# Three passes for batch 0 and difference passes of three batches moved last, in a graph-convolution kernel

**Profile.** How to read it: one execution, slowest core, us unless ns; L and a number is a source line. 1 busy time by engine, 2 the same in 40 slices (tenths; PEclk the granted TensorE clock), 3 DMA queues, 4 the chain that set the end, 5 groups by cost and what they waited for, 6 DMA issues and landing times.

```text
span 266.1 us, 3998 instructions; the slowest of 8 cores (263.1 to 266.1 us)
## 1 busy us (share of the span) xinstructions
PE 215.0 (81%) x1016; PEld 144.2 (54%) x1016; DVE 206.3 (78%) x464; ACT 153.9 (58%) x214; POOL 149.4 (56%) x100
## 2 busy tenths in 40 slices
PE   0008588978887765699989998999999989999994
PEld 0002245544554221237455666788878868888883
DVE  1688999789998877983896798899986286865945
ACT  2036888889998877953054666892256163744400
POOL 4015787847775876799880129000089854565552
PEclk9999999999999999999999999999999999999999
DMA  7999999999999999999700700000012442331412
GB/s 180 308 310 365 331 343 350 276 321 346 329 354 330 330 283 339 335 332 330 230 9 3 237 0 2 1 1 2 0 39 79 160 119 75 122 121 42 148 49 79
DMA packets 17078, 50.65 MB, mean 190 GB/s; under 512 B 1824, under 2 KB 3744, under 8 KB 16928
## 3 DMA queue, kind: packets, MB, share of 16 engines
q1 hardware_dynamic: 17056, 50.40, 57.3%
HBM read 46.20 MB, written 4.19 MB: 189 GB/s over the span
## 4 chain that ended last, share of the span: by engine, by line
PE 40%; DMA 32%; DVE 8%; issue 6%; ACT 5%; POOL 5%; SPq 2%; DVEq 0%; ACTq 0%; POOLq 0%
DMA stream<-x 30%; PE ps L1162 19%; PE ps L1176 5%; PE ps L1079 5%; ACT stream L495 4%; POOL xres L475 2%; PE ps L996 2%; DMA xres<-x 2%; SPq L371 2%; PE ps L1044 2%; PE ps L1056 1%; DVE masked L816 1%; POOL total L472 1%; PE ps L993 1%; PE ps L1109 1%
## 5 line engine op out<-in xcount | busy, mean ns | idle before, releaser
L695 DVE BATCH_NORM_STATS2 stats<-stream 128x6 f32<-128x512 f32 x128 | 84.7, 678 | 20.2 <-DMA stream<-x 19.8
L430 POOL TENSOR_TENSOR node_sums<-node_sums,stream 128x1024 f32<-128x1024 f32 x26 | 61.4, 2361 | 22.6 <-ACT stream L495 21.9
L996 PE MATMUL ps<-stream,ident_r 128*128 128x512 f32 x112 | 53.9, 606 | 20.3 <-ACT stream L495 20.3
L495 ACT ACTIVATE stream<-stream,shift,rstd 128x1024 f32<-128x1024 f32 x54 | 63.9, 1230 | 6.7 <-DVE shift L685 5.7
L996 PEld LDWEIGHTS ps<-stream,ident_r 128*128 128x128 f32 x112 | 19.2, 189 | 49.5 <-issue 49.4
L472 POOL TENSOR_TENSOR total<-total,columns 128x512 f32<-128x512 f32 x13 | 19.0, 1464 | 19.8 <-DVE total L927 19.8
L996 PE MATMUL ps<-own,ident_r 128*128 128x512 f32 x16 | 9.6, 731 | 22.7 <-ACT own L495 22.7
L1162 PE MATMUL ps<-w_high,h_digits 128*128 128x512 f32 x112 | 27.5, 389 | 0.0
L1162 PE MATMUL ps<-w_diff,h_digits 128*128 128x512 f32 x112 | 27.5, 389 | 0.0
L1162 PE MATMUL ps<-w_low,h_digits 128*128 128x512 f32 x104 | 25.7, 391 | 0.9 <-DVE h_digits L873 0.8
L924 DVE TENSOR_TENSOR first<-first,ps 128x512 f32<-128x512 f32 x13 | 8.9, 683 | 19.9 <-POOL xres L475 11.5
(11 more groups left out here) (123 smaller groups left out, 365.8 us busy)
## 6 DMA issues: line engine op xcount, KB each, us to landing
stream<-x SPq DMA_DIRECT2D x64, 512.0 KB, 16.5
xres<-x SPq DMA_DIRECT2D x8, 512.0 KB, 4.4
out<-xres SPq DMA_DIRECT2D x15, 256.0 KB, 2.0
thresholds<-edges SPq DMA_DIRECT2D x2, 896.0 KB, 19.7
thresholds<-edges SPq DMA_DIRECT2D x2, 768.0 KB, 21.1
thresholds<-edges SPq DMA_DIRECT2D x2, 640.0 KB, 18.9
stream<-diagonals SPq DMA_DIRECT2D x1, 1024.0 KB, 17.7
thresholds<-edges SPq DMA_DIRECT2D x2, 512.0 KB, 16.4
```

The lines of the kernel that those rows point to most:

```text
L430: pool.tensor_tensor(hsum[:, :], hsum[:, :], h_of(p, 0), ALU.add).then_inc(s_pool_sum, 1)
L495: act.activation(h_of(p, b), xin[:, p % XPAIRS, b, :], ACT.Relu, bias=shift[:, n:n + 1], scale=rstd[:, n:n + 1]).then_inc(s_h, 1)
L695: return dve.bn_stats(stats[:, t % 2, c // 2, 6 * f:6 * f + 6], xin[:, p % XPAIRS, b, half(f)])
L996: return pe.matmul(ps[:, f, :], ident[:, :], h_of(p, b)[:, half(f)], start=p == 0, stop=True, skip_group_check=True)
```

**Old kernel.**

| what | before |
|---|---|
| time, median of 3 runs | 267.63 us (267.13 to 268.26) |
| the profiled execution's own time | 268.33 us |
| span of its slowest core, and of the others | 266.1 us (263.1 to 266.1) |
| TensorE matmuls busy | 215.0 us, 81% of the span, 1016 of them |
| VectorE busy | 206.3 us, 78% |
| ScalarE busy | 153.9 us, 58% |
| GpSimd busy | 149.4 us, 56% |
| mean granted TensorE clock of the slowest core | 1.000 |
| 200 to 215 us: TensorE, VectorE, GpSimd busy | 15.00, 6.48, 11.28 us |
| 230 to 260 us: TensorE, VectorE, GpSimd busy | 30.00, 19.73, 16.40 us |

**Computes.**

```python
def _L0_gnn_ref(x, weight, bias, gumbel):
    N, B, T = (1024, 16, 128)
    xp = jnp.transpose(x, (2, 0, 1))
    n = xp.shape[0]
    x_avg = xp.mean(axis=1)
    x_norm = x_avg / jnp.maximum(jnp.linalg.norm(x_avg, axis=-1, keepdims=True), 1e-12)
    sim = (x_norm @ x_norm.T + 1.0) * 0.5
    sim_flat = sim.reshape(-1)
    score0 = sim_flat + gumbel[:, 0]
    score1 = 1.0 - sim_flat + gumbel[:, 1]
    adj = (score0 > score1).astype(xp.dtype).reshape(n, n)
    adj_sym = jnp.clip(adj + adj.T, 0.0, 1.0)
    nmask = jnp.clip(adj_sym + jnp.eye(n, dtype=xp.dtype), 0.0, 1.0)
    common = nmask @ nmask.T
    max_common = common.max()
    valid = adj_sym * (common > 1.0).astype(xp.dtype) > 0
    struct = jnp.where(valid, common / max_common * common, 0.0)
    W = adj * struct
    deg = W.sum(axis=0)
    dinv = jnp.where(deg > 0, deg ** (-0.5), 0.0)
    Wn = dinv[:, None] * W * dinv[None, :]
    xw = jnp.einsum('nbt,to->nbo', xp, weight)
    out = jnp.einsum('sd,sbt->dbt', Wn, xw) + bias
    return jnp.transpose(out, (1, 2, 0))
h = jnp.maximum(_layernorm(x, axis=-1), 0.0)      # x is (64, 128, 1024)
x = x + _L0_gnn_ref(h, adj, L0_gnn_bias, L0_gnn_gumbel)
```

**Change tried.** Batch 0 gets the same three products as the others. The products of the first three batches (DEFERRED = 3) are run as passes over both halves in the order of PASSES, with the three difference passes last, each pass into its own pair of banks. The high products are copied into tiles that are kept until the difference passes are done (`whole_sums` and the two rows of `raised`), the low ones are added as they come, and the difference ones are subtracted later (`take_diff`). Batch 1 is scaled and cut in four pieces. On VectorE the difference digits of a batch are formed in a call of their own, and the order of its work in the first three batches is new. The bias additions on ScalarE have new places. In the x stream the last four pairs are groups of their own in place of the last two, and a group's first small step comes ahead of the next group's first statistics.

```diff
-    GROUPS = [*([p, p + 1] for p in range(0, PAIRS - 2, 2)), [PAIRS - 2], [PAIRS - 1]]
+    SINGLES = 4
+    GROUPS = [*([p, p + 1] for p in range(0, PAIRS - SINGLES, 2)), *([p] for p in range(PAIRS - SINGLES, PAIRS))]
     LAST = len(GROUPS) - 1
+    FIRST_SINGLE = LAST + 1 - SINGLES
...
+        DEFERRED = 3
+        HIGH_BANKS, LOW_BANKS, DIFF_BANKS = ((0, 2), (7, 6), (0, 2)), ((1, 3), (4, 5), (1, 3)), ((7, 6), (0, 2), (4, 5))
+        PASSES = ((0, "high"), (1, "high"), (0, "low"), (1, "low"), (2, "high"), (2, "low"), (0, "diff"), (1, "diff"),
+                  (2, "diff"))
+
+        def pass_count(n, kind, f):
+            return 2 * PASSES.index((n, kind)) + f + 1
...
+        def sums_of(n, f):
+
+            return (whole_sums, raised[:, 0, :], raised[:, 1, :])[n][:, half(f)]
...
             def due(t, done):
-                if t == LAST - 2:
-                    return {1: [LAST - 1], 3: [LAST]}.get(done, [])
-                return [t + 1] if done == 2 and t < LAST - 2 else []
+                if t >= FIRST_SINGLE:
+                    return [t + 2] if done == 1 and t + 2 <= LAST else []
+                if t == FIRST_SINGLE - 1:
+                    return {1: [t + 1], 3: [t + 2]}.get(done, [])
+                return [t + 1] if done == 2 else []
...
-            scale_h(1)
+            scale_piece(0)
+            scale_piece(1)
+            high_piece(0)
+            scale_piece(2)
+            high_piece(1)
+            scale_piece(3)
+            high_piece(2)
+            high_piece(3)
...
+            act.wait_ge(s_high, 2)
+            keep_high(0)
             scale_h(2)
+            keep_high(1)
+            whole_high_h(2)
             add_bias(0)
-            act.wait_ge(s_cut, PIECES + 1)
-            high_h(1)
-            for n in range(OWN):
-                if n:
-                    add_bias(n)
-                for f in range(2):
-                    g = 2 * n + f
-                    if n == 0:
-                        act.wait_ge(s_prod, product_count(g, 0))
-                        act.activation(whole_sums[:, half(g)], ps[:, PRODUCT_BANKS[g][0], :], ACT.Copy, scale=1.0 / BASE
-                                       ).then_inc(s_total, 1)
-                        continue
-                    if g == 2 * OWN - 1:
-                        continue
+            scale_h(3)
+            add_bias(1)
+            keep_high(2)
+            add_bias(2)
+            whole_high_h(3)
+            scale_h(4)
+            for g in range(2 * DEFERRED, 2 * OWN):
+                n, f = divmod(g, 2)
+                if g < 2 * OWN - 1:
                     act.wait_ge(s_prod, product_count(g, product_order(g).index(0)))
-                    if g >= 4:
-                        act.wait_ge(s_second, g - 3)
+                    if g >= 2 * DEFERRED + 2:
+                        act.wait_ge(s_total, g - 1)
                     act.activation(first[:, g % 2, :], ps[:, PRODUCT_BANKS[g % 2][0], :], ACT.Copy,
                                    scale=(BASE + 1.0) / BASE ** 2).then_inc(s_first, 1)
-                    if f == (1 if n == 1 else 0) and n + 1 < OWN:
-                        act.wait_ge(s_cut, PIECES + n + 1)
-                        high_h(n + 1)
-                        if n >= 1 and n + 2 < OWN:
-                            scale_h(n + 2)
+                if f == 0:
+                    if n + 1 < OWN:
+                        whole_high_h(n + 1)
+                    if n + 2 < OWN:
+                        scale_h(n + 2)
+                    add_bias(n)
 
...
+                if waiting:
+                    stage, of = waiting.pop(0)
+                    stage(of)
...
                 if t == LAST:
 
-                    own_stages = [(stage, t) for stage in STAGES]
-                    waiting = [own_stages[0], waiting[0], own_stages[1], waiting[1], *own_stages[2:]]
+                    waiting = [(aggregate, t), waiting[0], *((stage, t) for stage in STAGES[1:])]
                 for stage, of in waiting:
                     stage(of)
...
+            def low_half(n, f):
+                dve.wait_ge(s_cut, PIECES * n + PIECES // 2 * (f + 1))
+                low_h(n, half(f))
+
+            def cut_second(p):
+                dve.wait_ge(s_scaled_h, p + 1)
+                cut(1, piece(p))
+
+            low_half(0, 0)
+            cut_second(0)
+            low_half(0, 1)
+            cut_second(1)
+            low_digit(VECTOR_LOW[0])
+            cut_second(2)
+            cut_second(3)
+            for i in VECTOR_LOW[1:]:
                 low_digit(i)
+            low_half(1, 0)
+            low_half(1, 1)
 
             def cut_all(n):
-                dve.wait_ge(s_scaled_h, n)
+                dve.wait_ge(s_scaled_h, PIECES + n - 1)
+                dve.wait_ge(s_h_high, high_count(n - 2))
+                dve.wait_ge(s_h_diff, n - 1)
+                cut(n, slice(0, N))
...
+            def whole_low_h(n):
+                dve.wait_ge(s_cut, high_count(n))
+                dve.wait_ge(*pass_done(n - 2, "low"))
+                low_h(n, slice(0, N))
...
+            def whole_diff_h(n):
+                dve.wait_ge(s_h_low, low_count(n))
                 if n >= 2:
-                    dve.wait_ge(s_h_high, PIECES + n - 1)
-                    dve.wait_ge(*batch_done(n - 2))
-                cut(n, slice(0, N))
-
-            def lower_digits(n):
-                dve.wait_ge(s_cut, PIECES + n)
-                low_h(n, slice(0, N))
-                dve.wait_ge(s_h_low, n + 2)
+                    dve.wait_ge(*pass_done(n - 2, "diff"))
                 diff_h(n, slice(0, N))
 
+            def add_low(n):
+
+                for f in range(2):
+                    dve.wait_ge(s_prod, pass_count(n, "low", f))
+                    dve.wait_ge(s_first, 2 * n + f + 1)
+                    dve.scalar_tensor_tensor(out=sums_of(n, f), in0=ps[:, LOW_BANKS[n][f], :], scalar=(BASE + 1.0) / BASE,
+                                             in1=sums_of(n, f), op0=ALU.mult, op1=ALU.add).then_inc(s_summed, 1)
+
+            def take_diff(n, f):
+
+                dve.wait_ge(s_prod, pass_count(n, "diff", f))
+                dve.wait_ge(s_summed, 2 * n + f + 1)
+                dve.tensor_tensor(sums_of(n, f), sums_of(n, f), ps[:, DIFF_BANKS[n][f], :], ALU.subtract
+                                  ).then_inc(s_total, 1)
+
             def combine(g):
 
-                n, f = divmod(g, 2)
-                low, _, diff = PRODUCT_BANKS[g % 2][1], None, PRODUCT_BANKS[g % 2][2]
-                if g >= 4:
+                low, diff = PRODUCT_BANKS[g % 2][1:]
+                if g >= 2 * DEFERRED + 2:
                     dve.wait_ge(s_y, g - 1)
                 dve.wait_ge(s_prod, product_count(g, 2))
-                dve.wait_ge(s_first, g - 1)
+                dve.wait_ge(s_first, g + 1)
                 dve.tensor_tensor(first[:, g % 2, :], first[:, g % 2, :], ps[:, diff, :], ALU.subtract
                                   ).then_inc(s_second, 1)
-                dve.wait_ge(s_second, g - 1)
+                dve.wait_ge(s_second, g + 1 - 2 * DEFERRED)
                 dve.scalar_tensor_tensor(out=total[:, g % 2, :], in0=ps[:, low, :], scalar=(BASE + 1.0) / BASE,
                                          in1=first[:, g % 2, :], op0=ALU.mult, op1=ALU.add).then_inc(s_total, 1)
 
-            cut_all(1)
-            lower_digits(1)
+            whole_diff_h(0)
+            cut_all(2)
+            whole_low_h(2)
+            add_low(0)
             for i in range(C):
                 difference(i)
-            cut_all(2)
-            lower_digits(2)
-            combine(2)
-            combine(3)
-            for n in range(2, OWN):
-                if n == 2:
-                    cut_all(n + 1)
-                    lower_digits(n + 1)
+            whole_diff_h(1)
+            add_low(1)
+            whole_diff_h(2)
+            add_low(2)
+            cut_all(3)
+            whole_low_h(3)
+            take_diff(0, 0)
+            take_diff(0, 1)
+            take_diff(1, 0)
+            take_diff(1, 1)
+            whole_diff_h(3)
+            take_diff(2, 0)
+            take_diff(2, 1)
+            for n in range(DEFERRED, OWN):
                 combine(2 * n)
                 if n + 1 < OWN:
-                    if n > 2:
-                        cut_all(n + 1)
-                        lower_digits(n + 1)
+                    cut_all(n + 1)
+                    whole_low_h(n + 1)
+                    whole_diff_h(n + 1)
                     combine(2 * n + 1)
...
+            def product(g, place):
+                n = g // 2
+                k = product_order(g)[place]
                 which, w_digit, s_digit = digits[k]
-                in_parts = halves[0] == 2 * OWN - 1 and place == 2
+                if g % 2 == 0:
+                    pe.wait_ge(s_digit, (high_count(n), low_count(n), n + 1)[k])
+                if g < 2 * DEFERRED + 2:
+
```

(121 more changed lines are left out.)

**Forecast.** TensorE was taken to set the end of the product stage; 267.6 - 4.6 + 0.4 + 5.5 - 0.5 = 268.4 us, stated as 268.2 because shorter waits seemed a little likelier, range 265.2 to 270.4.

**Effect.** Change in run time: +0.29%.

The changed kernel takes 267.95 us (median of 20 runs, 267.22 to 269.43); the kernel before took 267.19 us beside it (20 runs). The ratio is 1.0029, 95% interval 1.0015 to 1.0043: slower by some 0.8 us. One of the five runs of the kernel with six column products left out fell into a slower state of the chip (282.32 us, with a granted clock of 0.83 to 0.93 on the cores of one die), and its time further down is the median of the other four.

What follows compares the result with a forecast made beforehand.

Steps and rivals of the forecast that it cites:

- the first wait: Product stage: TensorE idles before the tenth half's products, waiting for the eighth half's combination, 219.1 to 224.6 us, 5.5 us.
- Sixteen matmuls and the old wait for batch 4's low digit off, 4.6 us: Product stage on TensorE: batch 0 drops from 64 to 48 matmuls, 3.7 us, and the old 0.9 us wait goes.
- Batch 1's difference digit 0.4 us late: Product stage: VectorE gives batch 1's difference digit about 0.4 us late, added to the time.
- GpSimd starts late, and x, bias, copy and combination follow in a chain to the tenth half: Output work: GpSimd starts about 202.2 us, not 193.7; batch 3's x lands 221.4; TensorE idles 5.5 us.
- Afterwards nothing more is lost: Product stage after the idle: GpSimd, 2.8 us a half, outruns TensorE, 5.5 us a half; no further loss.
- The last sums of the x stream 0.5 us sooner: First stage: statistics of pairs 28 and 29 aggregated sooner, so the last sums are ready some 0.5 us earlier.
- The strongest way to the other side: Batch 3's load of x lands early enough to leave only 2.5 us of TensorE idle: about 265.3 us.

**Why the prediction was right, and where its terms were off.**

The forecast was 268.2 us and no difference over 0.5%; measured were 267.95 us beside 267.19 us for the kernel before, 0.29% slower. The number was near in part by luck: the first wait was taken 1.8 us too long, and the low clock behind it, which the forecast put at nothing, took 1.8 us on average.

- **The main cause.** The matmuls that the change saves are given back by TensorE waiting for work that stands behind GpSimd's backlog. The product stage, from the first product to the last half-width run, took 90.43 us before (mean of eight cores) and 91.32 us after; with six of GpSimd's column products left out, and nothing else changed, it took 85.43 us and the kernel 262.60 us, 2.0% under the kernel before. So the passes are worth 5.0 us, and GpSimd's backlog takes 5.9 us back. The place that sets the size is the start of the eleventh half's products, which need the low digit of batch 5; VectorE forms it only behind a combination that waits for GpSimd's seventh half. With the column products left out they started 54.6 us after the first product, in the changed kernel at 60.5 us on average. With the bias addition of batch 3 moved back, or the first wait filled with matmuls, the seventh half was out at 54.3 us and they started at 60.0 and 60.1 us; with batch 0's difference products subtracted sooner it was out at 52.3 us and they started at 58.1 us. So some 5.5 of the 5.9 us are fixed there, and the first wait and the low clock mostly fill time that would be lost anyway.
- **Sixteen matmuls and the old wait for batch 4's low digit off, 4.6 us.** Right in kind; 5.0 us measured (90.43 - 85.43, the stage before the change less the stage without GpSimd's column products).
- **Batch 1's difference digit 0.4 us late.** Missed: in the changed kernel the three difference passes ran as one piece of 48 matmuls in 11.04 us without a wait.
- **GpSimd starts late, and x, bias, copy and combination follow in a chain to the tenth half.** Right in every link: the trace after shows 4.99 us of ScalarE at the load, 5.80 us of VectorE at the copy, 3.71 us of TensorE at the combination. The forecast was 5.5 us of idle, the measured mean 3.7 us. From the start of the products, GpSimd began at 31.5 us (forecast 202.2 - 169.6 = 32.6), its fourth half was out at 44.8 (46.4) and the eighth half was combined at 53.2 (55.0), while TensorE was there at 49.6 (49.5).
- **"Afterwards nothing more is lost".** This is the step that failed, twice. First, the idle dropped the granted clock: after 3.7 us without matmuls it was 0.50 (1.2 GHz) until 226 us on the slowest core, and 24 matmuls took 6.87 to 8.27 us in place of 5.44, mean loss 1.8 us. With twelve matmuls into an unused bank put into the wait, the run of eight behind it took 2.06 to 2.09 us on all eight cores, so none was at the low clock there. The Trainium skill, in TensorE: Matmul & The Clock Gate, section Part 1: The HAM clock gate, says that the array falls to half its clock after idling and needs steady work to get it back; the trace agrees. Second, there was another wait behind the first, for the low digit of batch 5: it starts only after VectorE's combination of the ninth half, which waits for GpSimd's seventh. With batch 3's bias addition moved behind the eighth half's copy, the first wait vanished, this one grew to 5.0 us, and the kernel took 269.69 us, 0.67% over the kernel before. GpSimd is faster than TensorE per half, but it starts with a backlog of six halves, and it hadn't worked this off when batch 5's low digit was needed.
- **The last sums of the x stream 0.5 us sooner.** Not borne out: with this part alone on the kernel before, the ratio was 0.9999 (0.9974 to 1.0023), and the products started at 168.09 us by the mean of the eight cores, 168.20 before. The interval alone doesn't rule out 0.5 us.

Put together, as the time was spent: -5.0 + 3.7 (wait) + 1.8 (low clock) + 0.4 (smaller gaps, the rest to the measured stage) = +0.9 us for the stage, beside +0.8 us measured for the kernel. That it is GpSimd's backlog is shown from two sides: less work for it removed the loss, and a start 3.2 us sooner, by subtracting batch 0's difference products earlier, cut the first wait from 3.7 to 0.9 us and the ratio from 1.0029 to 0.9965. What part of the backlog is the late start and what part is GpSimd and VectorE slowing each other down was not taken apart: of the 3.2 us gained at the start, 1.3 were lost again by the seventh half. Asking for batch 3's x as soon as batch 0 is stored, instead of behind the fourth half, was not tried either; it bears on the first wait, and with that one gone the second grew to 5.0 us.

The strongest way to the other side was a load of x that lands early. The load took 4.6 us from issue to landing where 5.4 was assumed (4.8 us before the change, the mean of the eight cores); that is a part of the smaller wait, far from enough to turn the result.

**What to carry to other kernels.**

When work on the busiest engine is removed by putting off its last partial result, look at who waits for that result: here the first six halves of output came to GpSimd close together, and counted from the first product 7.4 us later than before (31.5 against 24.1 us), and slots, loads and buffers behind it all moved with them. Follow the longest in-order chain through the other engines and ask at which count the busy engine first needs something from it; moving one link aside only brings the next one to light. An idle stretch on TensorE is to be booked with what the clock takes behind it, and a short one that ends under the low clock may hide a second wait.

**What the runs showed of the hardware.**

- The clock fell after waits of less than 2.5 us too: with batch 0's differences subtracted sooner, cores that waited 2.12, 2.41 and 2.39 us for batch 5's low digit then took 3.16, 2.92 and 3.40 us for a run of eight, while cores that waited 2.31 and 2.08 us took 2.09 us each. Each of these cores had waited 0.41 to 0.75 us once more some 8 us earlier. Waits of up to 1.81 us never did it in the product stage of any of these kernels. After 4.8 to 5.0 us, with batch 3's bias addition moved back, all eight cores took 3.75 us for the run of eight.
- GpSimd's product of 128x512 from two operands took 1.28 us alone and 2.27 us while VectorE formed a low digit, and VectorE's low digit took 1.23 us alone and 2.06 us then; both pay. VectorE's combinations, with one operand in PSUM, stayed at 0.69 us beside a busy GpSimd. The Trainium skill, in GPSIMD Engine Reference, section 1. Specifications, says that GpSimd shares its SBUF interfaces with VectorE and contends with VectorE's instructions of two SBUF inputs; the trace agrees.
